# Cross-attention over 1601 audio rows: set-up in three groups, the second batch's audio in idle buffers, K's second half ahead of most of V

**Profile.** The page is one execution under the profiler, slowest core; times in us unless marked ns, Lnnn a source line. Parts: engine busy times, 40 slices in busy tenths (PEclk is TensorE's granted clock), DMA queues, the critical chain, the costliest instruction groups (busy, mean ns, idle before and its releaser), DMA issues.

```text
span 807.9 us, 19761 instructions
## 1 busy us (share of the span) xinstructions
PE 782.9 (97%) x7517; PEld 532.1 (66%) x7517; DVE 634.2 (78%) x1379; ACT 587.1 (73%) x1109; POOL 344.5 (43%) x344
## 2 busy tenths in 40 slices
PE   5978999999999999999999999999999999999997
PEld 4845667666676667666766667666676666665553
DVE  6678889778987879787887879778897887779851
ACT  4712867787777877788677877778677877777685
POOL 7474421964149530775129630584317741020000
PEclk9875999999999999999999999999999999999999
DMA  4864667075642768146660857336680653514300
GB/s 150 191 94 64 115 128 125 2 108 159 99 79 29 114 149 136 20 72 146 107 121 2 125 147 118 55 48 96 152 142 9 91 105 58 97 26 70 62 5 14
DMA packets 49885, 73.28 MB, mean 91 GB/s; under 512 B 13160, under 2 KB 43384, under 8 KB 49792
## 3 DMA queue, kind: packets, MB, share of 16 engines
q1 hardware_dynamic: 49104, 72.03, 49.9%
q10 hardware_dynamic: 688, 0.00, 0.0%
HBM read 25.78 MB, written 6.87 MB: 40 GB/s over the span
## 4 chain that ended last, share of the span: by engine, by line
PE 91%; DVE 3%; DMA 3%; ACT 1%; issue 1%; SPq 1%; ACTq 0%
PE mixed L733 25%; PE found L709 22%; PE sides L417 18%; PE scores L685 13%; PE sides L628 3%; PE found L714 2%; PE sides L664 2%; PE sides L647 2%; PE sides L652 1%; DMA audio<-in_ctx 1%; DVE piece_max L892 1%; DMA text<-in_x 1%; PE sides L659 1%; DVE audio L427 1%; PE sides L640 1%
## 5 line engine op out<-in xcount | busy, mean ns | idle before, releaser
L892 DVE TENSOR_REDUCE piece_max<-found 128x1 f32<-128x512 f32 x768 | 500.5, 683 | 105.2 <-PE found L709 102.6
L859 ACT ACTIVATE probs<-scores 128x512 f32<-128x512 f32 x811 | 441.2, 597 | 157.7 <-PE scores L685 151.3
L685 PE MATMUL scores<-q_rows,k_rows 51*128 51x256 f32 x1622 | 314.6, 310 | 0.8 <-ACT probs L859 0.6
L709 PE MATMUL found<-k_rows,q_rows 51*128 51x512 f32 x768 | 293.5, 459 | 5.4 <-DVE piece_max L892 2.7
L709 PEld LDWEIGHTS found<-k_rows,q_rows 51*128 51x128 f32 x768 | 144.6, 189 | 132.3 <-DVE piece_max L892 95.6
L733 PE MATMUL mixed<-probs,v_rows 128*17 128x256 f32 x3328 | 223.2, 382 | 0.4 <-ACT probs L859 0.4
L685 PEld LDWEIGHTS scores<-q_rows,k_rows 51*128 51x128 f32 x1622 | 207.4, 185 | 7.3 <-ACT probs L859 3.7
L733 PEld LDWEIGHTS mixed<-probs,v_rows 128*17 128x17 f32 x3328 | 74.6, 96 | 69.7 <-ACT probs L859 1.6
L427 POOL TENSOR_SCALAR audio<-audio,mean_var,rstd 128x256 f32<-128x256 f32 x91 | 110.2, 1221 | 21.7 <-DVE rstd L1008 19.2
L1118 POOL TENSOR_TENSOR rstd<-var_eps,minus_half 128x13 f32<-128x13 f32 x8 | 19.6, 2456 | 151.6 <-DVE var_eps L992 151.6
L1154 POOL CAST audio_hi<-audio_t 128x512 fp32r<-128x512 f32 (+1 forms) x49 | 27.7, 565 | 89.7 <-ACT audio_t L809 89.7
(11 more groups left out here) (112 smaller groups left out, 771.1 us busy)
## 6 DMA issues: line engine op xcount, KB each, us to landing
k_rows<-k_parts SPq DMA_DIRECT2D x360, 100.1 KB
audio<-in_ctx SPq DMA_DIRECT2D x24, 512.0 KB, 5.1
q_rows<-q_scratch SPq DMA_DIRECT2D x48, 128.0 KB, 4.6
q_scratch<-q_parts SPq DMA_DIRECT2D x8, 512.0 KB, 7.1
k_rows<-v_rows SPq DMA_DIRECT2D x24, 100.1 KB
text<-in_x SPq DMA_DIRECT2D x8, 256.0 KB, 2.8
residual<-in_x SPq DMA_DIRECT2D x8, 256.0 KB, 4.0
out_dram<-result SPq DMA_DIRECT2D x8, 256.0 KB, 2.6
```

Of the source, the lines that this page charges most:

```text
L685: mm = nc.tensor.matmul(score_bank(b, at)[:, T * j:T * (j + 1)], k_rows[first:first + ALL_ROWS, 2 * q + j, P * c:P * (c + 1)], q_rows[firs ...
L709: mm = nc.tensor.matmul(bank[:, 0:FIND], q_rows[rows, b % 2, pair, P * c:P * (c + 1)], k_rows[rows, pair, FIND * piece:FIND * (piece + 1)] ...
L859: nc.scalar.activation(probs[:, k % PROBS, 2 * T * half:2 * T * (half + 1)], score_bank(b, at), ACT.Exp)\
L892: last = nc.vector.tensor_reduce(piece_max[:, q % 2, row, piece:piece + 1], bank[:, 0:FIND], AX.X, ALU.max)
```

**Old kernel.**

| what | value |
|---|---|
| time, median of 3 runs | 809.11 us (808.71 to 810.8) |
| the profiled execution's own time | 810.05 us |
| its span | 807.9 us |
| PE (TensorE) busy | 782.9 us, 97% of the span |
| DVE (VectorE) busy | 634.2 us, 78% |
| ACT (ScalarE) busy | 587.1 us, 73% |
| POOL (GpSimd) busy | 344.5 us, 43% |
| share of PE in the chain that ended last | 91% |
| first score matmul of batch 0 | 72.4 us |

**Task.**

```python
# x (8, 256, 256), ctx_2048 (8, 1601, 256), 16 heads of 16, float32
a = layer_norm(ctx_2048, gamma, beta)
Q = (x @ Wq.T)      # (8, 16, 256, 16) after the split into heads
K = (a @ Wk.T)      # (8, 16, 1601, 16)
V = (a @ Wv.T)
scores = einsum('bhtd,bhsd->bhts', Q, K) * 16 ** -0.5
attn = softmax(where(mask, scores, -inf), axis=-1)
out = einsum('bhts,bhsd->bhtd', attn, V) @ Wo.T
return x + tanh(gate) * out
```

**Patch.** The set-up is written out by hand in one order for all engines. Batch 0's layer norm goes in groups of 4, 4 and 5 chunks. The mask is loaded first and turned first. The audio of batch 1 is loaded into the unused ends of `probs` and into `residual`, `result` and `attn`. ScalarE writes both copies of every transposed chunk. In the order of the set-up's projections, K4 to K7 stand directly behind K3 and ahead of V4. The refinement of the reciprocal root has three links and not four. K's rows are waited for by pairs of heads and not by quads. The first quad's negated maxima go straight from `neg_turned` into `q_rows` in 16 transfers.

```diff
-FIRST_STEP = {"QT": 0, "QP": 0, "K": 20, "V": 20}
-FIRST_UNITS = sorted((at for at, u in enumerate(UNITS) if u[3] == 1), key=lambda at: first_step(UNITS[at]))
+FIRST_ORDER = "QT0 QP0 QP1 XT0 XT1 XT2 XT3 XT4 XT5 XT6 K0 V0 V1 K1 V2 V3 K2 K3 K4 K5 K6 K7 V4 V5 V6 V7 V8 V9 V10 V11 V12".split()
+FIRST_GROUPS = ((0, 4), (4, 8), (8, SC))

+        def second_audio(g):
+            if g < PROBS:
+                return probs[:, g, DC * D:DC * D + 2 * D].rearrange("p (c d) -> p c d", d=D)
+            return (residual, result, attn)[g - PROBS][:, :, :]

@@ sync: the first loads
+            sp.dma_start(mask_u8[:, :], mask).then_inc(mask_in, DMA)
             load_audio(sp, 0, [0])
             load_weight(2)
             load_text(sp, 0)
             load_audio(sp, 0, range(1, AUDIO_DMAS))
-            sp.dma_start(mask_u8[:, :], mask).then_inc(mask_in, DMA)
-            for n in (0, 1, 3):
+            for n in (0, 1):
                 load_weight(n)
+            load_weight(3)
+            load_second(sp)

@@ sync: the first quad's negated maxima
+            def load_first_neg():
+                sp.wait_ge(max_turned, 1)
+                for i in range(P // BLOCK):
+                    for part in range(NEGS):
+                        for par in range(2):
+                            frm = BLOCK * i + QUAD * TC * part + 2 * TC * par
+                            row = TILE * par + NEG_ROW + part
+                            sp.dma_start(q_rows[row:row + 1, 0, 0:2, :].bitcast(F32)
+                                           .rearrange("p h (c i t) -> p (h c) i t", c=TC, t=BLOCK)[:, :, i, :],
+                                         neg_turned[frm:frm + 2 * TC, :]).then_inc(first_neg_in, DMA)

@@ tensor: a quad's first search, and its 13th
-                    pe.wait_ge(quad_in[q], DMA * QUAD_DMAS * (b + 1))
+                    wait_pair(pe, 2 * q, b + 1)
...
+                if n == BIG_FINDS // 2:
+                    wait_pair(pe, 2 * q + 1, b + 1)

@@ tensor: the set-up
+                transpose_mask()
+                transpose_weight(2)
+                for name in FIRST_ORDER:
+                    if name == "XT2":
+                        transpose_weight(0)
+                        transpose_weight(1)
+                    if name == "V4":
+                        pe.wait_ge(taken["MT"], 1)
+                        transpose_weight(3)
+                    kind, index, n, at = first_unit(name)
+                    free_side(-1, at)
+                    unit(kind, index, n, at)

@@ vector: the set-up
-            def first_normalisation():
-                for c in range(SC):
-                    statistics(0, c)
-                    if c > 0:
-                        aggregate(0, c - 1)
-                aggregate(0, SC - 1)
-                add_eps(0)
-                split_weights()
-                for link in range(4):
-                    refine(0, link)
-                dve.wait_ge(rstd_ready, 1)
-                for c in range(SC):
-                    normalise(nc.vector, c)
+                first, second, third = groups_of(0)
+                gather(0, *first[1:])
+                add_eps(*first, first[2])
+                centre(*first)
+                gather(0, *second[1:])
+                add_eps(*second, second[2])
+                take(*first_unit("QP0"))
+                gather(0, *third[1:])
+                add_eps(*third, third[2])
+                take(*first_unit("QP1"))
+                centre(*second)
+                centre(*third)
+                take(*first_unit("XT0"))
+                take(*first_unit("XT1"))
+                split_weights()
+                take(*first_unit("XT2"))
+                take(*first_unit("XT3"))
+                take(*first_unit("K0"))
+                for name in ("XT4", "XT5", "XT6", "K1", "K2", "K3"):
+                    take(*first_unit(name))
+                dve.wait_ge(normed, SC)
+                for name in ("K4", "K5", "K6", "K7"):
+                    take(*first_unit(name))
+                gather(1, 0, SC)
+                add_eps(*groups_of(1)[0], 2 * SC)
+                for link in range(3):
+                    refine(link, *groups_of(1)[0])
```

More of the change, by code:

```diff
@@ L312, in xattn_kernel @@
         audio_high = sem("audio_high")
-        first_high = sem("first_high")
         v_mask = sem("v_mask")
         audio_in = [sem(f"audio_in{g}") for g in range(AUDIO_DMAS)]
+        second_in = [sem(f"second_in{g}") for g in range(SECOND_DMAS)]
         text_in = sem("text_in")
@@ L321, in xattn_kernel @@
         q_cleared = sem("q_cleared")
-        quad_in = [sem(f"quad_in{q}") for q in range(QUADS)]
+        pair_in = [sem(f"pair_in{pair}") for pair in range(PAIRS)]
         w_loaded = [sem(f"w_loaded{n}") for n in range(4)]
@@ L343, in wait, with wait_pair, wait_quad @@
             eng.wait_ge(semaphore, value)
+        def wait_pair(eng, pair, times):
+            eng.wait_ge(pair_in[pair], DMA * PAIR_DMAS[pair % 2] * times)
+        def wait_quad(eng, q, times):
+            for pair in (2 * q, 2 * q + 1):
+                wait_pair(eng, pair, times)
         def exists(b):
@@ L354, in side_units, with first_unit, raw_audio, audio_loaded @@
         def side_units(b, k):
[L356 to L360, removed]
+            return [(u[1], u[2], b + u[3], at) for at, u in enumerate(UNITS)
+                    if u[0] == k and b >= 0 and 0 <= b + u[3] < B]
+        def first_unit(name):
+            kind = name.rstrip("0123456789")
+            return kind, int(name[len(kind):]), 0, FIRST_AT[name]
+        def second_audio(g):
+            if g < PROBS:
+                return probs[:, g, DC * D:DC * D + 2 * D].rearrange("p (c d) -> p c d", d=D)
+            return (residual, result, attn)[g - PROBS][:, :, :]
+        def raw_audio(n, c):
+            return second_audio(c // 2)[:, c % 2, :] if n == 1 else audio[:, c, :]
+        def audio_loaded(n, c):
+            return (second_in[c // 2], DMA) if n == 1 else (audio_in[c // 4], DMA * (n if n > 1 else 1))
+        def groups_of(n):
+            if n == 0:
+                return [(m, lo, hi) for m, (lo, hi) in enumerate(FIRST_GROUPS)]
+            return [(len(FIRST_GROUPS) + n - 1, 0, SC)]
         def is_first(n, at):
@@ L421, in weight_bank, with normalise @@
         def weight_bank(n):
-            return (found[:, 1, :], found[:, 2, :], scores[:, 0, :], scores[:, 1, :])[n]
-        def normalise(engine, c):
-            engine.tensor_scalar(audio[:, c, :], audio[:, c, :], mean_var[:, c, 0:1], rstd[:, c:c + 1],
+            return (found[:, 1, :], found[:, 2, :], scores[:, 0, :], found[:, 0, :])[n]
+        def normalise(engine, n, c):
+            rows = P if c < SC - 1 else SLAST
+            engine.tensor_scalar(audio[0:rows, c, :], raw_audio(n, c)[0:rows], mean_var[0:rows, c, 0:1],
+                                 rstd[0:rows, c:c + 1],
                                  ALU.subtract, ALU.mult).then_inc(normed, 1)
@@ L440, in load_audio, with load_second @@
                 else:
-                    if b == 0:
-                        sp.wait_ge(audio_pad, 1)
                     sp.dma_start(audio[0:SLAST, SC - 1, :], ctx[b, (SC - 1) * P:S, :])\
                       .then_inc(audio_in[g], DMA)
+        def load_second(sp):
+            for g in range(SECOND_DMAS):
+                if g < SECOND_DMAS - 1:
+                    sp.dma_start(second_audio(g), ctx[1, 2 * P * g:2 * P * (g + 1), :].rearrange("(c p) d -> p c d", p=P))\
+                      .then_inc(second_in[g], DMA)
+                else:
+                    sp.dma_start(second_audio(g)[0:SLAST, 0, :], ctx[1, (SC - 1) * P:S, :]).then_inc(second_in[g], DMA)
         def load_text(sp, b):
@@ L497, in load_k @@
                                      parts_of_k(n, q // 2)[frm:frm + HD, part, 0:S].bitcast(F32))\
[L498 to L503, removed]
+                          .then_inc(pair_in[2 * q + j // 2], DMA)
+            def load_first_neg():
+                sp.wait_ge(max_turned, 1)
+                for i in range(P // BLOCK):
+                    for part in range(NEGS):
+                        for par in range(2):
+                            frm = BLOCK * i + QUAD * TC * part + 2 * TC * par
[3 more added lines that the diff above has]
+                                         neg_turned[frm:frm + 2 * TC, :]).then_inc(first_neg_in, DMA)
             def load_neg(n, q):
+                if n == 0 and q == 0:
+                    load_first_neg()
+                    return
                 sp.wait_ge(max_turned, QUADS * n + q + 1)
-                wait(sp, neg_in[q], 2 * DMA * n)
+                wait(sp, neg_in[q], 2 * DMA * (n - (q == 0)))
                 sp.dma_start(neg_scratch[q].rearrange("r (i t) -> i r t", i=P // BLOCK), neg_turned[:, :])                  .then_inc(neg_stored[q], DMA)
-                sp.wait_ge(neg_stored[q], DMA * (n + 1))
+                sp.wait_ge(neg_stored[q], DMA * (n + (q > 0)))
```

(144 more changed lines are left out.)

53 lines of the change are left out of this document (27 added, 26 removed).

**After the run.** Change in run time: +2.3%.

The changed kernel takes 828.22 us (median of 4 runs, 827.96 to 829.21), against 809.68 us for the kernel before on the same chip. The ratio is 1.023, with a 95% interval of 1.021 to 1.025: 18.5 us slower.

The account below looks back on a forecast made before the run. TensorE was taken as the steady limit (97% busy), so only an earlier first score counted: -6 us for VectorE's first maximum, +1 for the transfers, half a microsecond kept for PE's low-clock waits, giving 804.5 us, range 801 to 809.

Parts of the forecast that it names:

- The change touches only what comes before the first score: Whole kernel: only the work ahead of batch 0's first score changes, so the gain is how much earlier that score runs.
- The second audio's landing: Set-up: batch 1's audio, landing at 41.1 us, held VectorE's first maximum to 49.56; new buffers take that away.
- I had put 5.2: Set-up, VectorE: the thirteen statistics of the second batch's audio take 5.2 us.
- K's first piece near 22 us: Set-up, TensorE: K's first piece starts near 22 us, against 25.76 before.
- centring in groups ends 2 us earlier: Set-up, VectorE: centring batch 0's audio in groups ends some 2 us earlier.
- VectorE reaches the first maximum at 43.6 us: First search: VectorE comes to its first maximum at about 43.6 us, 6 us earlier than before.
- I had summed 11.6: Set-up, TensorE: eight pieces of K at about 1.1 us and four of V at 0.7, ending near 34.
- Sixteen transfers at 0.28 us each: First quad's negated maxima: sixteen transfers, 0.28 us issue each plus a landing of some 2 us, take 6.5 us.
- lose 1 us against the way by memory: Ahead of the first score: replacing the way through memory by sixteen transfers gives back about 1 us.
- the way to a slower kernel: Before the first score: 0.6 us per transfer, score at 72, half clock delaying K 3 us more; 812 us; slower 0.09.
- turned maxima at 61 us: First quad: its turned maxima, ready at 66.9 us before, come near 61.
- the 5 of the forecast: Whole kernel: the summed gain of 5 us, from -6 for the earlier first maximum and +1 for the transfers.

**Why the prediction was wrong.**

The main cause of the loss is that GpSimd's fills of K's row buffer, freed from their wait, ran while VectorE centred batch 0's audio. Each fill of 2.9 us held one centring operation, of 0.36 us otherwise, until it ended. With the fills moved away alone the kernel took 816.56 us and not 828.22; three of these fills laid over the centring of the kernel before, with nothing else changed, made it 6.9 us slower (815.26 us).

1. The change touches only what comes before the first score: two thirds true. Of 18.5 us, 12.5 are a later first score (84.86 against 72.4 us), and 6.0 us came after it.
2. The second audio's landing holds VectorE's first maximum back, and the new buffers take it away. That they take it away is right: the statistics of batch 1 ran without a wait, behind K's last low part, and took 5.3 us (48.75 to 54.0) where I had put 5.2, and the power took 2.43. What held the first maximum back was misread. In the kernel before, VectorE was through with the refinement at 46.95 and then stood for 2.6 us, until 49.56, for the first search; so the search was the last wait there, and not the landing.
3. K's first piece near 22 us, because centring in groups ends 2 us earlier: this is the step that failed. I priced the nine later chunks at the 0.36 us that the kernel before showed, and did not ask what GpSimd would do there. The diff's GpSimd code shows it: the fills for quads 1 to 3 no longer waited for the low parts of the audio, and the fill for quad 0, ahead of the power before, now stood behind the powers. The nine chunks took 13.4 us, against 3.3 with the fills moved away. K's first piece came at 34.05, 12 us later than forecast; with the fills moved away it came at 24.48. The Trainium skill, page "SBUF — State Buffer", section "Who interferes with whom", says that whichever of a GpSimd operation and a VectorE operation in a two-port mode starts first keeps a shared pair of ports for its whole length, and that the other blocks fully; it names `tensor_scalar` among the operations that can enter such a mode. The trace agrees: one held operation for each fill, ending within 0.15 us of it. It says too that a VectorE operation with at most one SBUF input, outside those modes, does not contend with GpSimd; the trace agrees, with 0.74 us for two statistics and 0.57 us for each low part of K under the same fills.
4. VectorE reaches the first maximum at 43.6 us: it was 57.33. Of these 13.7 us, 12 are the later first piece of K, and the rest came because eight pieces of K and four of V took 13.5 us, at half clock until 38 us, where I had summed 11.6. With the fills moved away the maximum was at 46.94, still 3.3 us late. There K's first piece was 2.5 us later than forecast. Two smaller GpSimd operations still lay over VectorE, a clear of two rows of `q_rows` and the fill for quad 0; by an estimate from their rows (four chunks in 2.34 us at 0.36 each otherwise; 3.34 us from the held operation to the first link of the next refinement, against 2.98 without a fill there) they cost 1.3 us. The other 1.2 us were not traced to a cause; by so much the groups gained less than I had put. Then the pieces of K and V took 12.6 us and not 11.6.
5. Sixteen transfers at 0.28 us each take 6.5 us with their landing, and lose 1 us against the way by memory: the step of the sum was right and its price wrong. They took 0.62 us each, 9.94 in all; the last was issued at 83.1 us, and the score ran at 84.86, after TensorE had stood for 4.9 us. From the turned maxima to the score it was 11.1 us, against 5.5 by memory, so the loss was 5.6 us and not 1. Sending the maxima by memory again took off 5.9 us of the kernel's time. The 0.28 us was the issue of another transfer. The prediction did name 0.6 us as the way to a slower kernel, but it started from turned maxima at 61 us, and they came at 73.73.
6. Missed altogether: the two mask rows ahead of K's twelve transfers in each quad. SyncE's queue was without a pause between two quads' negated maxima, so this order made the later ones go out up to 1.4 us later, and land later, around the last quad of a batch. Putting the mask rows back behind K's gave back 5.7 us, all of it behind the first score (735.1 us from there to the end, against 741.5), and SyncE's queue fell from 11% to 1% of the chain that ended last.

Undone together the three costs gave back 21.2 us, where the single gains sum to 23.3; the kernel then takes 806.99 us, 3 us under the kernel before (810.18 us in the same round). So what is left of the change, the groups, the idle buffers, the order of K's second half and the smaller edits, was worth 3 us and not the 5 of the forecast, with the two smaller GpSimd operations still over VectorE. What the order of K's second half is worth by itself was not measured.

**What to carry to other kernels.**

When a change takes a wait from an engine that is off the critical path, look at what that engine does next and which operations it will now lie over. In these traces a long fill on GpSimd did no harm over VectorE's statistics or over operations that read PSUM, and much over a chain of `tensor_scalar` within SBUF. Count transfers, not bytes, where a small result must arrive, and where a queue runs without pause look at every reordering on it, in the steady part too.

**What the runs showed of the hardware.**

- A fill of 128x3328 on GpSimd (2.9 us) delays a VectorE `tensor_scalar` within SBUF to its own end: 2.45 to 3.04 us for an operation of 0.36, 3.47 where a copy of 0.55 us on GpSimd stood ahead of the fill, and 2.38 for one of 0.17 on 13 columns; GpSimd's three fills lost only 0.1 us (8.84 against 8.76). A fill of only two partitions, 2x2048 in 1.80 us, did the same: the first of four centring operations took 1.38 us. In the changed kernel four of nine centring operations were held by four fills of `k_rows`, so the loss went with the number of fills and not with that of the operations.
- The delay of an operation can be more than what it costs: a `tensor_scalar` of four columns took 1.32 us instead of 0.17 under a fill, and the work behind it came 0.36 us later.
- A transfer of four pieces of 32 elements from SBUF into a row of SBUF took SyncE's queue 0.62 us, as long as one of sixteen rows of 1601 elements (about 0.6 us), while two rows of 512 from memory took 0.28 us. Why the small one costs so much was not tried.
- A write of 128x32 to memory took 2.0 us from the issue to the next step in a free queue (73.88 to 75.90). At the last quad of batches 0 to 6 it took 2.00 to 2.45 us behind the mask rows and 2.69 to 3.11 behind K's rows.
